# A chain of four transformer layers on one core: routing weights of the routed FFNs spread by DMA, and a reordered opening

## What was changed

Three things. The selection matmuls and their weights (two pieces of 512 columns) go. Instead the routing step makes a third copy of the unsplit weights, ScalarE copies their 16 rows to `SCX`, and SyncE issues two DMAs per spread that copy one row each to 64 partitions of one of three buffers in SBUF. VectorE's first multiply now takes up product x spread weight, and the second takes the activation, which ScalarE leaves in place in its PSUM bank; so that bank comes free only after the second multiply (`h_ready`). In FFN2, with one multiply, four banks take turns. The second multiply follows the first of the same block, not one block later. In the opening, GpSimd keeps only the low parts of the first group of weights, ScalarE makes the high parts (but the first), and VectorE, ScalarE and TensorE take the chunks in turn. Weight loads and spreads share SyncE, which now issues the loads between the spreads.

```diff
...
+                whole = SC2[:, :, 2 * NH:3 * NH].rearrange("p t (e d) -> p t e d", d=D_)
+                for k in parts:
+                    i = nc.vector.tensor_copy(whole[:, k, :, 0] if D_ == 1 else whole[:, k.start, :, :], src_(k))
...
             if pos == 10:
                 a.wait_ge(weights_t, r + 1)
+                for g_ in range(max(8 * r - 3, 0), 8 * r):
+                    a.wait_ge(spread_loaded[g_ % 3], 32 * (g_ // 3 + 1))
+                rows = slice(2 * NH, 3 * NH)
+                nc.scalar.activation(SCX[rows, :], R[rows, :], ACT.Copy).then_inc(weights_row, 1)
                 nc.scalar.activation(SCT[:, bass.ds(c % 2 * CH, CH)], R[:, :], ACT.Copy)\
                     .then_inc(weights_sb, 1)
...
+        FIRST_LOWS = [(0, 1), (1, 2), (2, 3), (3, READY_AT["w2_0"])]
+
+        def piece_high_act(a, i):
+
+            _, _, _, at_, _, n = PIECES[i]
+            a.wait_ge(piece_loaded[i % STAGES], 16 * (i // STAGES + 1))
+            nc.scalar.activation(WH[:, at_:at_ + n], STG[:, i % STAGES, 0:n], ACT.Copy).then_inc(piece_high, 1)
 
...
-        AO = [buf[0], buf[1]]
         MO = [buf[2], buf[3]]
         HO = [buf[4], buf[5], buf[6]]
         MADE_H, MADE_L = (w_[:, _end - 2 * CH:_end] for w_ in (WH, WL))
-        AO4, HO4 = [buf[k] for k in range(4)], [buf[4 + k] for k in range(4)]
+        HO4 = [buf[4 + k] for k in range(4)]
         HI4 = [rbuf[0][:, :], rbuf[1][:, :], MADE_H[:, 0:CH], MADE_H[:, CH:2 * CH]]
         LO4 = [rbuf[2][:, :], rbuf[3][:, :], MADE_L[:, 0:CH], MADE_L[:, CH:2 * CH]]
-        SP2, Y2 = [SP[:, :], U[1]], [Y[:, :], U[0]]
+        G4, Y2 = [G[0], G[1], SP[:, :], U[1]], [Y[:, :], U[0]]
+        SPB = [buf[0], buf[1], SPX[:, :]]
 
         def deep_of(f):
 
             return f is FFN2
 
-        def act_out(f, n):
-
-            return AO4[n % 4] if deep_of(f) else AO[n % 2]
+        def first_bank(f, n):
+
+            return G4[n % 4] if deep_of(f) else G[n % 2]
+
+        def spread_no(f, c, b):
+
+            return f.spread0 + f.spread * c + b // f.spread_every
+
+        def spread_wait(eng, f, c, b):
+            g_ = spread_no(f, c, b)
+            eng.wait_ge(spread_loaded[g_ % 3], 32 * (g_ // 3 + 1))
+            return SPB[g_ % 3]
 
...
         def ffn_first(pe, f, c, b):
             n = block_no(f, c, b)
-            if in_stage(f, c, b, 2):
-                pe.wait_ge(act_done, n - 1)
-            mm3(G[n % 2][:, :], wh(f.up, b * P), (chunk(XH, c, PAD), chunk(XL, c, PAD)), True, True)\
+            if deep_of(f):
+                if in_stage(f, c, b, 4):
+                    pe.wait_ge(h_ready, n - 3)
+                elif b >= 2:
+                    body_start(pe, f.tail, 0)
+            elif in_stage(f, c, b, 2):
+                pe.wait_ge(h_ready, n - 1)
+            mm3(first_bank(f, n)[:, :], wh(f.up, b * P), (chunk(XH, c, PAD), chunk(XL, c, PAD)), True, True)\
                 .then_inc(first_full, 1)
 
         def ffn_second(pe, f, c, b):
@@ -917,15 +947,14 @@
         def ffn_activate(a, f, c, b):
             n = block_no(f, c, b)
             a.wait_ge(first_full, n + 1)
-            if f.gate:
-                if in_stage(f, c, b, 2):
-                    a.wait_ge(mul_done, n - 1)
-                nc.scalar.activation(act_out(f, n), G[n % 2][:, :], ACT.Silu).then_inc(act_done, 1)
+            bank_ = first_bank(f, n)[:, :]
+            if b == f.plain_block:
+                a.wait_ge(h_ready, n - 1)
+                nc.scalar.activation(MO[n % 2], bank_, ACT.Silu).then_inc(act_done, 1)
+            elif f.gate:
+                nc.scalar.activation(bank_, bank_, ACT.Silu).then_inc(act_done, 1)
             else:
-                if in_stage(f, c, b, 4):
-                    a.wait_ge(h_ready, n - 3)
-                nc.scalar.activation(act_out(f, n), G[n % 2][:, :], ACT.Relu, bias=raw("b1_2", b, 1))\
-                    .then_inc(act_done, 1)
+                nc.scalar.activation(bank_, bank_, ACT.Relu, bias=raw("b1_2", b, 1)).then_inc(act_done, 1)
 
...
-            def spread(c, b):
-                if b == f.plain_block or b % f.spread_every:
-                    return
-                n = block_no(f, c, b)
-                if b == 0:
-                    pe.wait_ge(weights_sb, f.router0 + c + 1)
-                if deep_of(f) and in_stage(f, c, b, 4):
-                    pe.wait_ge(h_ready, n - 2)
-                elif deep_of(f):
-                    body_start(pe, f.tail, 0)
-                elif in_stage(f, c, b, 1):
-                    pe.wait_ge(h_ready, n)
-                o = EXACT_AT["sel16"][0] + b // f.spread_every * P
-                nc.tensor.matmul(spread_bank(f, c, b), WE[:, o:o + P], SCT[:, bass.ds(c % 2 * CH, CH)],
-                                 start=True, stop=True).then_inc(spread_full, 1)
-
...
+                        pe.wait_ge(weights_sb, f.router0 + c + 1)
...
-                for at_ in lagged(f, c, b, 1 if f.gate else 0):
-                    spread(*at_)
                 for at_ in lagged(f, c, b, f.lag):
                     down(*at_)
...
             def gate(c, b):
 
                 n = block_no(f, c, b)
-                v.wait_ge(act_done, n + 1)
                 v.wait_ge(second_full, n + 1)
                 if in_stage(f, c, b, 2):
                     v.wait_ge(h_ready, n - 1)
-                nc.vector.tensor_tensor(MO[n % 2], AO[n % 2], U[n % 2][:, :], ALU.mult).then_inc(mul_done, 1)
+                if b == f.plain_block:
+                    v.wait_ge(act_done, n + 1)
+                    other = MO[n % 2]
+                else:
+                    other = spread_wait(v, f, c, b)
+                nc.vector.tensor_tensor(MO[n % 2], other, U[n % 2][:, :], ALU.mult).then_inc(mul_done, 1)
 
             def weigh(c, b):
 
                 n = block_no(f, c, b)
-                v.wait_ge(mul_done if f.gate else act_done, n + 1)
+                v.wait_ge(act_done, n + 1)
+                if f.gate:
+                    v.wait_ge(mul_done, n + 1)
                 if deep_of(f):
                     if in_stage(f, c, b, 4):
                         v.wait_ge(hl_ready, n - 3)
                 elif in_stage(f, c, b, 3):
                     v.wait_ge(hl_ready, n - 2)
-                src = MO[n % 2] if f.gate else act_out(f, n)
                 if b == f.plain_block:
-                    nc.vector.tensor_copy(hidden(f, n), src).then_inc(h_ready, 1)
+                    nc.vector.tensor_copy(hidden(f, n), MO[n % 2]).then_inc(h_ready, 1)
                 else:
-                    v.wait_ge(spread_full, f.spread0 + f.spread * c + b // f.spread_every + 1)
-                    nc.vector.tensor_tensor(hidden(f, n), src, spread_bank(f, c, b), ALU.mult).then_inc(h_ready, 1)
+                    other = MO[n % 2] if f.gate else spread_wait(v, f, c, b)
+                    nc.vector.tensor_tensor(hidden(f, n), other, first_bank(f, n)[:, :], ALU.mult).then_inc(h_ready, 1)
 
             for b in range(f.blocks):
                 if f is FFN0 and (c, b) == (0, 1):
                     centre_weights(v, chain)
                 if f.gate:
-                    late = lagged(f, c, b, 1)
-                    if len(late) > 1:
-                        weigh(*late.pop(0))
                     gate(c, b)
-                    for at_ in late:
-                        weigh(*at_)
-                else:
-                    weigh(c, b)
+                weigh(c, b)
...
         def stage0_pe(pe, c, hook):
             if c == 0:
                 pe.wait_ge(made_ready, 1)
-            pe.wait_ge(xl_ready, min(c + 2, NC))
+            pe.wait_ge(xl_ready, c + 1)
             bank_, e = (Y, SP)[c % 2][:, :], c % 2
             if c >= 2:
                 pe.wait_ge(yt_ready, c - 1)
             for k in range(TAPS):
+                if k == PAD + 1 and c + 1 < NC:
+                    if c < 2:
+                        first_turn(pe, c + 2)
+                    pe.wait_ge(xl_ready, c + 2)
                 if c == NC - 1 and k == 3:
                     front_pe(pe, 1, 0, 2)
                 mm3(bank_, wh("taps", k * P), (chunk(XH, c, k), chunk(XL, c, k)), k == 0, False)
             pe.wait_ge(s_low, c + 1)
             mm3(bank_, wh("wt0s"), (rbuf[e][:, :], rbuf[2 + e][:, :]), False, True).then_inc(y_full, 1)
-            if c == 0:
-                first_turn(pe, NC - 1)
...
+            def first_pieces(c):
+
+                for i in range(*FIRST_LOWS[c]):
+                    piece_at[i] = (0, 0)
+                    _, _, _, at_, _, n = PIECES[i]
+                    s_ = STG[:, i % STAGES, 0:n]
+                    if i == 0:
+                        g.wait_ge(piece_loaded[i % STAGES], 16)
+                        nc.gpsimd.tensor_scalar(WH[:, at_:at_ + n], s_, 1.0, 0.0, ALU.mult, ALU.add).then_inc(gate_high, 1)
+                        g.wait_ge(gate_high, 1)
+                    else:
+                        g.wait_ge(piece_high, i)
```

(152 more changed lines are left out.)

## The computation

```python
def _L0_ffn_ref(hidden_states, gate_w, w1, w3, w2):      # 16 experts, top 4, hidden 64
    probs = jax.nn.softmax(jnp.einsum('th,eh->te', x, gate_w), axis=-1)
    topk_w, topk_idx = jax.lax.top_k(probs, TOP_K)
    topk_w = topk_w / jnp.sum(topk_w, axis=-1, keepdims=True)
    scores = jnp.einsum('tk,tke->te', topk_w, one_hot)
    act = jax.nn.silu(einsum('th,ehi->tei', x, w1)) * einsum('th,ehi->tei', x, w3)
    expert_out = jnp.einsum('tei,eih->teh', act, w2)
    return jnp.einsum('teh,te->th', expert_out, scores)
# _L1_ffn: sigmoid router, 16 experts, top 2, the same gated form, plus one shared expert
# _L2_ffn: softmax router, 8 experts, top 2, hidden 256, relu(x W1 + b1) W2 + b2
x = L0_attn_x
x = x + _L0_attn_ref(_layernorm(x), ...)   # exponential average over time, matmul, 5-tap convolution
x = x + _L0_ffn_ref(_layernorm(x), ...)    # routed
x = x + _L1_attn_ref(_layernorm(x), ...)   # windowed attention
x = x + _L1_ffn_ref(_layernorm(x), ...)    # routed
x = x + _L2_attn_ref(_layernorm(x), ...)   # gated linear scan
x = x + _L2_ffn_ref(_layernorm(x), ...)    # routed
x = x + _L3_attn_ref(_layernorm(x), ...)   # linear attention with an FFN of its own
x = x + _L3_ffn_ref(_layernorm(x), ...)    # dense
```

## Baseline

| | us |
|---|---|
| time, median of 2 | 823.16 (822.52 to 823.79) |
| the profiled execution's own time | 821.93 |
| its span | 820.1 |
| TensorE busy | 717.0 (87%) |
| VectorE busy | 620.7 (76%) |
| ScalarE busy | 532.2 (65%) |
| GpSimd busy | 380.6 (46%) |

### Its profile

How to read it: one execution, slowest core, us unless ns; L and a number is a source line. 1 busy time by engine, 2 the same in 40 slices (tenths; PEclk the granted TensorE clock), 3 DMA queues, 4 the chain that set the end, 5 groups by cost and what they waited for, 6 DMA issues and landing times.

```text
span 820.1 us, 12167 instructions
## 1 busy us (share of the span) xinstructions
PE 717.0 (87%) x4018; PEld 468.4 (57%) x4018; DVE 620.7 (76%) x1441; ACT 532.2 (65%) x834; POOL 380.6 (46%) x394
## 2 busy tenths in 40 slices
PE   3879899879898899999778999998799899997877
PEld 2667667545565468777557777763333333433666
DVE  6887886764656667777767779988988868886684
ACT  5355456846564555564636766777789867877675
POOL 5737765430522135545219987764333425421330
PEclk9999999965868599999969999999999989999999
DMA  4200000110101000000001000000000000000001
GB/s 143 80 13 18 14 16 14 42 28 14 28 13 34 1 2 1 0 1 1 0 1 39 1 2 0 1 1 0 1 1 1 1 0 1 1 1 1 2 0 52
DMA packets 9614, 11.67 MB, mean 14 GB/s; under 512 B 720, under 2 KB 5712, under 8 KB 9552
## 3 DMA queue, kind: packets, MB, share of 16 engines
q1 hardware_dynamic: 9552, 10.89, 4.6%
HBM read 9.84 MB, written 1.05 MB: 13 GB/s over the span
## 4 chain that ended last, share of the span: by engine, by line
PE 48%; DVE 20%; POOL 12%; ACT 10%; issue 9%; DMA 0%; DVEq 0%; ACTq 0%; POOLq 0%
POOL rbuf L1109 3%; PE y_bank L767 3%; PE up_banks L1417 3%; POOL WL L2350 2%; PE gate_banks L767 2%; PE y_bank L769 2%; PE y_bank L768 2%; PE gate_banks L769 2%; PE gate_banks L768 2%; PE up_banks L767 2%; DVE B L1929 2%; DVE B L1927 2%; PE up_banks L769 2%; PE up_banks L768 2%; DVE XN L417 2%
## 5 line engine op out<-in xcount | busy, mean ns | idle before, releaser
L1109 POOL TENSOR_TENSOR rbuf<-B,rbuf 128x512 fp32r<-128x512 f32 x96 | 124.4, 1298 | 79.4 <-ACT rbuf L1025 78.7
L1066 DVE TENSOR_TENSOR B<-B,up_banks 128x512 f32<-128x512 f32 x68 | 46.5, 684 | 36.6 <-PE up_banks L769 20.2
L923 ACT ACTIVATE B<-gate_banks 128x512 f32<-128x512 f32 x68 | 40.6, 599 | 50.9 <-PE gate_banks L769 49.6
L1082 DVE TENSOR_TENSOR B<-B,spread_bank 128x512 f32<-128x512 f32 x96 | 64.7, 680 | 11.0 <-issue 4.1
L1025 ACT ACTIVATE rbuf<-B 128x512 fp32r<-128x512 f32 x100 | 62.6, 626 | 13.1 <-DVE B L1082 10.1
L767 PE MATMUL gate_banks<-XH,WH 128*128 128x512 f32 x152 | 66.8, 439 | 0.0
L769 PE MATMUL gate_banks<-XH,WL 128*128 128x512 f32 x152 | 61.9, 407 | 0.0
L768 PE MATMUL gate_banks<-XL,WH 128*128 128x512 f32 x152 | 61.8, 407 | 0.0
L508 POOL TENSOR_SCALAR small<-small 128x4 f32<-128x4 f32 x32 | 8.1, 252 | 112.4 <-DVE small L398 112.0
L927 ACT ACTIVATE B<-gate_banks,WR 128x512 f32<-128x512 f32 x64 | 43.9, 688 | 23.0 <-PE gate_banks L769 22.4
L1939 ACT ACTIVATE B<-B,VEC 128x1024 f32<-128x1024 f32 x48 | 54.9, 1144 | 0.0
(11 more groups left out here) (381 smaller groups left out, 2183.0 us busy)
## 6 DMA issues: line engine op xcount, KB each, us to landing
STG<-in_w_split SPq DMA_DIRECT2D x27, 256.0 KB, 2.7
X<-in_x SPq DMA_DIRECT2D x4, 256.0 KB, 4.9
out<-X SPq DMA_DIRECT2D x4, 256.0 KB, 2.3
WR<-in_w_raw SPq DMA_DIRECT2D x1, 524.5 KB, 4.0
STG<-in_w_exact SPq DMA_DIRECT2D x2, 256.0 KB, 2.8
STG<-in_w_split SPq DMA_DIRECT2D x5, 64.0 KB, 1.9
STG<-in_w_split SPq DMA_DIRECT2D x1, 192.0 KB, 2.4
STG<-in_w_split SPq DMA_DIRECT2D x1, 128.0 KB, 2.0
```

Source lines behind the costliest of these rows:

```text
L923: nc.scalar.activation(act_out(f, n), G[n % 2][:, :], ACT.Silu).then_inc(act_done, 1)
L1066: nc.vector.tensor_tensor(MO[n % 2], AO[n % 2], U[n % 2][:, :], ALU.mult).then_inc(mul_done, 1)
L1082: nc.vector.tensor_tensor(hidden(f, n), src, spread_bank(f, c, b), ALU.mult).then_inc(h_ready, 1)
L1109: e_.tensor_tensor(lo, hidden(f, n), hi.bitcast(F32), ALU.subtract).then_inc(hl_ready, 1)
```

## Forecast, written ahead of the run

TensorE was taken to set the pace in the two gated FFNs, GpSimd and VectorE to be nearly full in the third, GpSimd's weight splitting to bound the opening. Sum: -7.5 - 2 - 6 + 5 = -10.5 us, about 812.5, range 801 to 826.

## On the chip

The edit cost 65.5% of the run time.

The changed kernel took 1356.33 us (median of 11, 1349.69 to 1366.25), the kernel before 821.0 us (median of 10, 812.41 to 830.5) beside it: a ratio of 1.6548 with a 95% interval of 1.6478 to 1.6619. It is slower by 535 us. The forecast was 812.5 us in a range of 801 to 826.

A forecast was written before the change was run, and what follows sets the result against it.

The forecast's parts named there:

- a 256 KB transfer landed in 2.7 us: Spread weights of each chunk: a 256 KB transfer lands in 2.7 us, about 3.5 us with ScalarE's copy.
- The argument about buffers: Spreads between the chunk starts: three buffers give some 8 us to renew one, enough for a 2.7 us landing.
- 5 us for latency: First and third FFNs, where the first chunk's weights come last: nothing hides the transfer, a loss of about 2 x 2.5 us.
- The other side that was named: Spread from one partition lands in 8 us or more; 0.5 us wait in each of 96, about 850 us; slower by over 2%: 0.09.
- The 22 us of matmuls taken away: Selection matmuls, 0.23 us each: 15 us in the gated FFNs, counted as 7.5; 7 us in the third, counted as 2.
- the gate bank is held until the second multiply: Gated FFNs: bank held past the Silu, so long VectorE steps reach TensorE; a reason to count half of 15 us, 7.5.
- The opening: Before stage 0: GpSimd's weight splitting is the chain; relieved, TensorE starts some 4 us earlier, its 72 matmuls become the limit; 6 us gain.

## Afterwards

### Why the prediction was wrong

**The main cause.** The change copies one row of SBUF to 64 partitions, 192 times, and all those bytes come from 16 neighbouring partitions, each DMA reading one of them. SyncE's issue of such a DMA took 4.75 us in the median; for 128 KB that is 27.6 GB/s. A spread (two such DMAs, the routing weights of one block, or of two in the third FFN, on all 128 partitions) so took 9.5 us, three times the 3.07 us of a block in the first FFN before the change, and VectorE waited 613.6 us for the 96 spreads. Reading 64 different partitions instead, with the same bytes and packets, brought the kernel from 1356 to 840 us; reading four partitions spaced by four gave 852 us, four adjacent ones 1541 us. The Trainium skill, in "SBUF — State Buffer", under "Door 1: The DMA port swizzle", says that DMA reaches SBUF by 16 ports, eight partitions each in two groups of four neighbours, and gives 27.6 GB/s measured over a single port. The trace agrees: 27.6 GB/s by the median issue, 25.0 GB/s by the arrivals of the run with four adjacent partitions (a spread every 10.5 us), and four spaced partitions moved 88 GB/s where the adjacent ones moved 30.

**The failed step: "a 256 KB transfer landed in 2.7 us", so three buffers were enough.** That row was a weight load: 128 rows of HBM to 128 partitions. The sum took its landing time for a spread of the same size, each half of which reads one source partition; a half (128 KB) landed 15.5 us after its issue. The argument about buffers also asked the wrong question. More buffers cover a latency; they cannot cover a rate. One spread was needed every 3 us (in the third FFN, where it serves two blocks, every 4) and one came every 8 to 10 us, so any number of buffers would have drained. The prediction's 5 us for latency stood where 613.6 us of waits came.

**The other side that was named.** The prediction did name a slow spread from one partition as the strongest way to lose, at 850 us. The mechanism was the right one, the price was not: it assumed a wait of 0.5 us in each of the 96 spreads, and it was 6.4 us. (Its sum was also loose: 823.16 + 48 less its gains of 15.5 is 856, not 850.) Nor was a rate worked out from the number of partitions read; the chance of 0.09 for slower was not earned by any row.

**Latency at the start of chunks: counted at two places, 5 us in all.** The prediction saw it only where the first chunk's weights come last, in the first and third FFN. It is paid at seven of the twelve chunk starts. With the transfer made cheap (64 source partitions, 840 us), VectorE waited for the spreads at all four starts of the first FFN (3.0 to 5.0 us), at the first of the second (4.8) and at the first two of the third (3.7 and 1.3), and once inside a chunk (1.8): 26.9 us in all. At the longer ones ScalarE's copy, issue and landing stood between the end of the routing and VectorE's first multiply. In the later chunks of the second FFN the ninth block, which has no routing weight, covered them: there one copy began at 327.01 us, and the first multiply of the new chunk at 330.68 without a wait. With the first three spreads of each chunk freed from the routing the time was 823.81 us, 16 us less. Through HBM, with one hop more, it was 865 us.

**The 22 us of matmuls taken away: counted as 9.5 us of gain.** With the transfers cheap and the chunk starts freed, the kernel was still not faster: 823.81 us, 1.0087 of the one before (1.0034 to 1.014), though 6.1 us of waits for spreads were left in it. TensorE was busy 21.0 us less (696.0 against 717.0), and its waits grew by 22.3 us (97.4 to 119.7). The selection matmul's waits of 6.2 us went too, but those for GpSimd's low parts ahead of a down product grew from 6.0 to 18.7 us, and those for VectorE's copies of the routing weights, of which the change makes one more, from 5.3 to 10.7. That a selection matmul had partly filled time in which TensorE would otherwise have waited is a reading of this; no run adds the matmuls back. In that run the last Relu of FFN2 came at 542.4 us against 543.9, 1.5 us early, and even that was gone at the end (820.7 against 820.1 us of span). Executions of one kernel differ by more than that (812.41 to 830.5 us before the change). That the gate bank is held until the second multiply, which the prediction feared, cost only 4.0 us of waits.

**The opening: 6 us of gain, none measured.** The first up product of FFN0 began at 40.89 us after the change and at 40.65 before. The forecast read the chain through GpSimd's weights and took it for the only bound. VectorE's statistics for the same norm were a second branch, almost as late. VectorE, kernel before, then after (start us, us, idle time before and what ended it):

```profile
32.58 0.38 DVE L398 BATCH_NORM_AGGREGATE small<-small 128x2 f32<-128x6 f32 x4
```

```profile
26.71 0.69 DVE L655 TENSOR_TENSOR rbuf<-S,rbuf 128x512 fp32r<-128x512 f32 x1 [3.26 <-ACT rbuf L650]
...
33.66 0.38 DVE L404 BATCH_NORM_AGGREGATE small<-small 128x2 f32<-128x6 f32 x4
```

Before, the statistics were ready at 32.96 us and GpSimd took them up at 33.58: the weights held the norm up by 0.6 us at most. After, GpSimd is free and waits 3.9 us for VectorE, whose statistics end at 34.04. Three scans of 1.3 to 2.3 us and the copies to low parts still stand before them in its order, and VectorE stood idle for 3.3 us until ScalarE had copied the state. ScalarE was late there itself: it normalised the last chunk at 22.37 us, where it had done so at 15.78 before, and made the high part of a weight piece and the copies of that chunk before it came to this one.

TensorE did start stage 0 earlier, 14.5 instead of 15.9 us, which is 1.4 us and not 4, and none of it lasted. The ninth matmul came 0.8 us early (18.07 against 18.83), as more of those before it ran at the slower pace shown at the end. Then the transposes of the third chunk, which the new order puts inside the convolution, waited 1.3 us for ScalarE, and the tenth matmul came at 20.16 us, 1.1 us later than before (19.09).

### What to carry to other kernels

Price a DMA by the side that is narrower, and count which partitions it reads: one row copied to many partitions runs at the rate of one path out of SBUF (27.6 GB/s here), whatever the packets and the number of engines; spread the source over partitions, or read it from elsewhere (64 source partitions: 840 us, through HBM: 865 us, one partition: 1356 us). Ask first for the rate that a stage needs (256 KB every 3 us) and only then for latency and buffers. A chain of waits names one bound; before counting its removal as gain, look how late the next branch arrives at the same join, and whether the work taken off the busiest engine stood where that engine would have waited.

### What the runs showed of the hardware

- Four neighbouring source partitions are one path: 30 GB/s with partitions 32 to 35, 88 GB/s with 32, 36, 40 and 44, all else equal (60 to 150 us, one run each).
- A DMA whose source has 4 rows outermost, each read 16 times, left the DMA share at 0.25 in both of these runs, where one row read 64 times had 0.83 to 0.86 for 30 to 35 GB/s: a high share of busy DMA engines says that they are occupied, not that they move much. The Trainium skill, in "DMA: Bandwidth & Descriptors", under "Rules for kernel authors", says that the slowest dimension larger than one sets how many engines a DMA uses; the share of 0.25 agrees with four of 16.
- A slow queue shows at its issuer: with one source partition SyncE's issue took 4.75 us in the median, with 64 of them 0.60, and a weight load in the same queue as the slow copies was held just as long (4.75 us).
- TensorE's first matmuls lay 0.43 us apart until about 18 us, in both kernels, however early they began, and 0.23 us after that. The granted clock reads 1.00 (2.4 GHz) over this stretch, so the profile's clock does not show this pace; its cause is open. Stage 0's start of the kernel after:

```profile
15.52 0.63 PE L790 MATMUL y_bank<-XH,WL 128*128 128x512 f32 x1
15.94 0.63 PE L788 MATMUL y_bank<-XH,WH 128*128 128x512 f32 x1
...
20.48 0.39 PE L789 MATMUL y_bank<-XL,WH 128*128 128x512 f32 x1
20.71 0.39 PE L790 MATMUL y_bank<-XH,WL 128*128 128x512 f32 x1
```
